# A state-space layer with routed experts on one Trainium2 core: the first chain's banks and steps, the place of gates and logits, and a new order table

## The chip, the core and the metric

One core of a Trainium2 chip. Its engines run side by side, each with its own queue of instructions in a fixed order: TensorE (PE) multiplies into PSUM; VectorE (DVE), ScalarE (ACT) and GpSimd (POOL) work on SBUF, and the first two on PSUM as well; SyncE (SP) starts DMA transfers. Semaphores hold an instruction back until others are done. The metric is the device time of one execution in microseconds, the median of several; lower is better.

## The reference

Per batch (4 of them, 256 steps, hidden size 512), on the layer-normed input `xn`:

```python
u, gate = split(xn @ W_in.T)                    # 1024 channels each
u = silu(causal_conv4(u) + conv_b)
dt, B, C = split(u @ Wx.T, [32, 48])            # 32, 16, 16
dt, B, C = rmsnorm(dt), rmsnorm(B), rmsnorm(C)  # each with its weights
delta = softplus(dt @ Wdt.T + dt_bias)
state = exp(delta * A) * state + delta * u * B  # 16 states, scan over 256 steps
y = (sum(state * C) + u * D) * silu(gate)
s = y @ W_out.T
e = argmax(xn @ gate_w.T + gate_b)              # one of 8 experts
out = x + s * silu(xn @ expert_w[e].T + expert_b[e])
```

All in float32.

## The kernel before

**Tiles.** 128 channels of one batch are a unit (32 units), two units a pair. A unit's scan over 16 states is cut into 4 chunks of 4 states x 256 steps, 128 chunks in all. A chunk q passes through: ACT writes exp(delta * A) into one of two PSUM tiles dA (four activations, `exps`, L643); DVE multiplies w = delta * u with B (`product`, L851; in 25 units POOL does it for chunk 1, L534) and scans (`scan`, L862); POOL multiplies with C (L543); PE sums the states by eight transposes into the bank yp (`sum_states`, L1069, two slots behind the scan). Six state buffers go round. The rows B and C are stored to DRAM and read back broadcast to all partitions (SP).

**Order.** Every engine walks through one plan: slots q = -1 to 133, in each the chunk's own work first and then a list of tasks. Slots -1, 0 and 1 are written out by hand (`at[-1]`, `at[0]`, `at[1]` in `timetable`), the others come from the table `AT` (a slot for each task of a kind) and from `FIRST` (the order of kinds within a slot). An engine takes from a list the tasks that have work for it. Kinds that matter here: LN and LF, layer norm of a token tile (DVE, its power on POOL, L556); T and TA, its transpose (PE) and copy (ACT); U, UA, UC, SU, the projection of a pair (PE), its copy scaled by the last tap (ACT, L732), three more taps (DVE, L896), Silu (ACT, L774); X, XS, XM, XR, XP, XN, the product with Wx, then the norm: Square and a copy to nt (ACT, L742, L743), the mean (PE), plus epsilon (DVE, L1000), Ln and Exp (ACT, L747, L749), four steps (DVE, L1011 to L1015); D, DX, DE, DP, DW, DM, delta of a pair: product (PE), Abs and Relu, Exp and Ln (ACT), sum and w (POOL), copy of w to the PSUM tile wp (ACT); G, GP, GA, SG, a gate's matmul, whole or in four pieces, its copy, its Silu; LG, the logits of one token tile (PE, 8 columns wide); CH, RT, RO, RP, the choice of the expert and the slots of its tokens (DVE, PE); SC, their scatter (POOL); XT, XA, E, EV the experts; Y, B, BA, O, OM, OA the output.

**Banks.** PE's tasks take two PSUM banks mp in turn, each waiting for the one before it in its bank; some take a bank that is idle then (`SPARE_BANKS`). ACT has two function tables, one with Silu and one with Exp and Ln; each Silu outside the first stage stands between two table loads (L684).

**The prologue.** Slot -1 takes the first batch from its input to the first scan: two token tiles, four pairs of U, X, norm, delta. Only half of delta's first pair is needed for chunk 0 (`softplus_first_half`, `first_w`): ACT does Abs, Relu, Exp, Ln of that half, POOL adds (L564), DVE makes w (L966) and the first product, with B from PSUM, where PE spreads it (BB).

## Time and profile before

| | us |
|---|---|
| median of 3 runs (lowest, highest) | 521.33 (520.9, 522.24) |
| the profiled execution | 522.91 |
| its span, first to last instruction | 520.9 |

The page gives busy shares of 94% for DVE, 85% for PE, 82% for POOL and 74% for ACT, and a mean granted clock of TensorE of 0.931. In a row of a timeline the first two numbers are start and duration, in us; the bracket at its end is how long the engine sat idle before it, and what ended that. Merged rows carry their count behind an x.

### The profile page before, as it was taken

The numbers are of one execution on the slowest core, as the hardware profiler recorded it, in microseconds if no ns is written. First come the engines' busy times: TensorE is split into PE (matmuls) and PEld (weight loads), VectorE is DVE, ScalarE is ACT, GpSimd is POOL, SyncE is SP. The second block draws the span as 40 slices with busy tenths as digits, with TensorE's granted clock in tenths as the row PEclk, the third lists the DMA queues.
The fourth block names the chain that finished last, engine by engine and source line by source line (L and its number), as shares of the span: only waits on it lengthen the run. The fifth ranks groups of instructions, "written<-read, shape, count | busy, mean of one in ns | idle before, by whom it ended". The sixth has DMA issues, their size and how long they took to land.

```text
span 520.9 us, 7066 instructions
## 1 busy us (share of the span) xinstructions
PE 441.2 (85%) x2200; PEld 324.2 (62%) x2200; DVE 488.7 (94%) x471; ACT 383.3 (74%) x819; POOL 424.9 (82%) x222
## 2 busy tenths in 40 slices
PE   6999889899888999999976888998894935776886
PEld 6858656557555667556555767667683824675654
DVE  4679889999999999999899999999899999999994
ACT  1568649786997756878998868598996976866550
POOL 2027939999959479898969999999979899999993
PEclk9999699999999999999987798999996777788999
DMA  8729512747258951373046400001205302200002
GB/s 269 276 63 398 209 59 95 269 157 270 84 201 311 363 195 28 141 274 125 20 164 215 170 1 0 1 20 43 60 25 188 135 21 60 60 2 0 22 25 76
DMA packets 21620, 66.38 MB, mean 127 GB/s; under 512 B 2800, under 2 KB 3312, under 8 KB 19408
## 3 DMA queue, kind: packets, MB, share of 16 engines
q1 hardware_dynamic: 18816, 57.73, 31.2%
q0 software_dynamic: 2256, 8.13, 4.4%
q8 instruction: 17, 0.28, 0.2%
q14 instruction: 19, 0.16, 0.1%
q10 hardware_dynamic: 512, 0.09, 0.1%
HBM read 53.74 MB, written 12.19 MB: 127 GB/s over the span
## 4 chain that ended last, share of the span: by engine, by line
DVE 19%; issue 12%; PE 11%; ACT 8%; POOL 5%; DVEq 0%; POOLq 0%; ACTq 0%
DVE st L862 11%; PE mp L1066 7%; DVE st L851 6%; PE yp L1069 4%; POOL st L543 4%; ACT dA L643 4%; ACT L684 2%; DVE ur L896 1%; POOL st L534 1%; ACT ur L774 0%; ACT fg L785 0%; DVE ygt L1036 0%; ACT ur L732 0%; ACT spx L801 0%; ACT dl L801 0%
## 5 line engine op out<-in xcount | busy, mean ns | idle before, releaser
L543 POOL TENSOR_TENSOR st<-st,cb 128x1024 f32<-128x1024 f32 x127 | 297.7, 2360 | 34.0 <-DVE st L862 22.3
L862 DVE TENSOR_TENSOR_SCAN st<-dA,st 128x1024 f32<-128x1024 f32 x128 | 289.9, 2274 | 0.4 <-ACT dA L643 0.3
L643 ACT ACTIVATE dA<-dl,ch 128x255 f32<-128x255 f32 x512 | 212.6, 465 | 49.0 <-DVE st L862 48.6
L1069 PE MATMUL yp<-cst,st 128*128 128x128 f32 x1024 | 141.0, 294 | 21.6 <-POOL st L543 21.6
L1069 PEld LDWEIGHTS yp<-cst,st 128*128 128x128 f32 x1024 | 128.2, 153 | 31.0 <-POOL st L543 27.1
L851 DVE TENSOR_TENSOR st<-wp,bb 128x1024 f32<-128x1024 f32 x102 | 122.0, 1197 | 3.1 <-PE yp L1069 1.6
L1066 PE MATMUL mp<-shared,yd 128*128 128x256 f32 (+1 forms) x224 | 62.4, 433 | 3.1 <-ACT yd L766 1.9
L534 POOL TENSOR_TENSOR st<-wsb,bb 128x1024 f32<-128x1024 f32 x25 | 58.9, 2357 | 0.0
L1066 PE MATMUL mp<-shared,xgt 128*128 128x512 f32 x120 | 54.3, 595 | 1.8 <-ACT dl L801 1.0
L1066 PE MATMUL mp<-xnt,wu 128*128 128x256 f32 x224 | 53.5, 396 | 2.6 <-DVE fg L921 2.3
L1066 PEld LDWEIGHTS mp<-shared,yd 128*128 128x128 f32 x224 | 44.3, 205 | 15.3 <-issue 7.0
L1066 PE MATMUL mp<-wg,xnt 128*128 128x512 f32 x112 | 50.7, 599 | 3.6 <-DVE ur L896 2.2
L1066 PEld LDWEIGHTS mp<-xnt,wu 128*128 128x128 f32 x224 | 43.9, 200 | 10.7 <-DVE fg L921 2.7
L896 DVE SCALAR_TENSOR_TENSOR ur<-mp,ch,ur 128x255 f32<-128x255 f32 (+2 forms) x84 | 33.9, 471 | 4.8 <-ACT ur L732 4.8
L1066 PEld LDWEIGHTS mp<-wg,xnt 128*128 128x128 f32 x112 | 20.4, 190 | 28.1 <-issue 22.2
L684 ACT ACT_TABLE_LOAD x29 | 37.2, 1283 | 0.5
L1066 PEld LDWEIGHTS mp<-shared,xgt 128*128 128x128 f32 x120 | 21.6, 190 | 24.0 <-issue 21.5
L1069 PE MATMUL yp<-cst,ud 128*128 128x128 f32 x64 | 14.2, 307 | 24.0 <-DVE ygt L1036 24.0
L556 POOL TENSOR_TENSOR rstd<-mv,half 128x1 f32<-128x1 f32 x8 | 5.3, 668 | 30.5 <-DVE mv L879 30.5
L1069 PEld LDWEIGHTS yp<-cst,ud 128*128 128x128 f32 x64 | 7.8, 150 | 34.5 <-issue 33.4
L732 ACT ACTIVATE ur<-mp,ch 128x256 f32<-128x256 f32 x28 | 14.2, 556 | 18.3 <-PE mp L1066 18.3
L1066 PE MATMUL mp<-nt,wdt 32*128 32x256 f32 x62 | 19.4, 435 | 7.9 <-DVE fg L1049 4.3
(129 smaller groups left out, 403.1 us busy)
## 6 DMA issues: line engine op xcount, KB each, us to landing
shared<-in_exp_w SPq DMA_DIRECT2D x15, 1024.0 KB, 5.0
bb<-bc_by_state SPq DMA_DIRECT2D x16, 512.0 KB, 4.3
cb<-bc_by_state SPq DMA_DIRECT2D x16, 512.0 KB, 5.7
tokens_by_expert<-xr POOLq DMA_DIRECT2D x1, 3840.0 KB, 14.8
fg<-tokens_by_expert SPq DMA_DIRECT2D x15, 256.0 KB, 5.4
ebr<-in_exp_b SPq DMA_DIRECT2D x15, 256.0 KB, 5.3
expert_rows<-yr SPq DMA_DIRECT2D x15, 256.0 KB, 2.0
shared<-in_x SPq DMA_DIRECT2D x8, 256.0 KB, 6.4
```

What stands on the lines that cost most here:

```text
L534: nc.gpsimd.tensor_tensor(state(q), wsb[:, (i % 2) * STEPS:(i % 2 + 1) * STEPS].unsqueeze(1).broadcast_to([P, NC, STEPS]), bb[:, c * CW:(c ...
L543: nc.gpsimd.tensor_tensor(st[:, q % R_STATE, :], st[:, q % R_STATE, :], cb[:, c * CW:(c + 1) * CW], ALU.mult).then_inc(cm_done, 1)
L556: nc.gpsimd.tensor_tensor(rstd[:, t[1]:t[1] + 1], mv[:, t[1], 1:2], half[:, 0:1], ALU.pow).then_inc(rstd_done, 1)
L643: last = nc.scalar.activation(dA[q % 2][:, n * STEPS + 1:(n + 1) * STEPS], dl[:, i % R_DELTA, 1:STEPS], ACT.Exp, scale=ch[:, j, at:at + 1])
L684: nc.scalar.preload_act_table_set(name)
L732: last = nc.scalar.activation(ur[:, (2 * p + h) % R_U, :], m[:, h * STEPS:(h + 1) * STEPS], ACT.Identity, scale=ch[:, j, TAPS - 1:TAPS], b ...
L851: nc.vector.tensor_tensor(state(q), w[:, (i % 2) * STEPS:(i % 2 + 1) * STEPS].unsqueeze(1).broadcast_to([P, NC, STEPS]), rows.rearrange("p ...
L862: nc.vector.tensor_tensor_scan(st[:, q % R_STATE, :], dA[q % 2][:, :], st[:, q % R_STATE, :], 0.0, ALU.mult, ALU.add).then_inc(scan_done, 1)
L896: ins = nc.vector.scalar_tensor_tensor(out=o[:, k:STEPS], in0=m[:, h * STEPS:(h + 1) * STEPS - k], scalar=ch[:, j, TAPS - 1 - k:TAPS - k], ...
L1066: return nc.tensor.matmul(o, l, r, start=start, stop=stop, skip_group_check=True)
L1069: return nc.tensor.matmul(o, src, ident, is_transpose=True, start=start, stop=stop, skip_group_check=True)
```

## The change

In the prologue: pairs 2 and 3 of U get a bank for each half (`u_bank`), with semaphores for the first halves, so that ACT and DVE begin on one while PE fills the other; the Silu of pair 3 is cut in two; the first normalisations of tiles 4 to 7 move among the convolutions. XR is gone for all batches: XP takes Ln from the bank of XM, with epsilon as its bias (a column of `half`), and in batch 0 the copy to nt comes behind Exp. DVE, not POOL, adds the first half of delta. The exponentials of chunk 0 follow the first half's Ln at once, and the second half's Abs and Relu wait until behind them. Products 1 to 3 read w from SBUF (wsb) and not from wp. Gate tiles 0 and 1 are done whole, with both transposes before them, ahead of all eight logits, which stood between their pieces. The numbers of `AT`, `FIRST`, `B_LOAD_AT` and one of `POOLED_UNITS` are new.

```diff
-    "UC": (5, 5, 7, 22, 34, 37, 40, 53, 68, 81, 83, 84),
+    "UC": (5, 5, 7, 22, 34, 37, 40, 51, 68, 81, 83, 83),
-    "SG": (2, 7, 23, 25, 57, 57, 89, 95),
+    "SG": (1, 7, 23, 24, 56, 56, 89, 95),
...
-              ("U", 0), ("UA", 0), ("UC", 0), ("U", 1), ("UA", 1), ("UC", 1), ("SU", 0),
-              ("U", 2), ("UA", 2), ("UC", 2), ("SU", 1), ("U", 3), ("UA", 3), ("UC", 3), ("T", 2), ("T", 3), ("SU", 2),
-              ("TA", 2), ("TA", 3), ("SU", 3),
-              ("LN", 4), ("LN", 5), ("LF", 4), ("LF", 5), ("X", 0), ("G", 0, 0), ("XS", 0), ("XM", 0), ("XR", 0),
-              ("T", 4), ("T", 5), ("GP", 0, 0, 1), ("GP", 0, 0, 2), ("GP", 0, 0, 3),
-              ("XP", 0), ("TA", 4), ("TA", 5), ("XN", 0), ("LN", 6), ("LN", 7), ("LF", 6), ("CL", 0),
-              ("D", 0), ("BB", 0), ("DX", 0), ("GA", 0, 0), ("DP", 0), ("DW", 0), ("DM", 0)]
-    at[0] = [("T", 6), ("TA", 6), ("LG", 0), ("G", 0, 1), ("LG", 1), ("GP", 0, 1, 1), ("LG", 2), ("GP", 0, 1, 2),
-             ("LG", 3), ("GP", 0, 1, 3), ("T", 7)]
-    at[1] = [("TA", 7), ("GA", 0, 1), ("LG", 4), ("LG", 5), ("LG", 6), ("LG", 7)]
+              ("U", 0), ("UA", 0), ("UC", 0), ("LN", 4), ("U", 1), ("UA", 1), ("UC", 1), ("SU", 0), ("LN", 5),
+              ("U", 2), ("UA", 2), ("UC", 2), ("SU", 1), ("U", 3), ("UA", 3), ("UC", 3), ("SU", 2), ("SU", 3),
+              ("LF", 4), ("LF", 5), ("LN", 6), ("LN", 7),
+              ("X", 0), ("XS", 0), ("T", 2), ("XM", 0), ("XP", 0), ("XN", 0), ("T", 3), ("TA", 2), ("TA", 3),
+              ("T", 4), ("T", 5), ("TA", 4), ("TA", 5), ("G", 0, 0), ("LF", 6), ("LF", 7), ("CL", 0),
+              ("D", 0), ("BB", 0), ("DX", 0), ("DM", 0), ("GP", 0, 0, 1), ("T", 6), ("T", 7), ("TA", 6), ("TA", 7), ("GP", 0, 0, 2), ("GP", 0, 0, 3), ("G", 0, 1), ("GP", 0, 1, 1), ("GP", 0, 1, 2), ("GP", 0, 1, 3),
+              ("DP", 0), ("DW", 0)]
+    at[0] = [("LG", 0), ("LG", 1), ("LG", 2), ("LG", 3), ("LG", 4), ("LG", 5), ("LG", 6), ("LG", 7), ("GA", 0, 0), ("GA", 0, 1)]
+    at[1] = []
...
+        def u_bank(p, h):
+
+            if p == 2:
+                return dA[1][:, 0:STEPS] if h else yp[:, 0:STEPS]
+            if p == 3:
+                return dA[1][:, 2 * STEPS:3 * STEPS] if h else wp[:, 0:STEPS]
+            return bank(("U", p))[:, h * STEPS:(h + 1) * STEPS]
...
                         if p == 0:
-                            pool.wait_ge(log_half, 1)
-                            pool.wait_ge(relu_half, 1)
-                            nc.gpsimd.tensor_tensor(dl[:, 0, :], dl[:, 0, :], spx[:, 0:STEPS], ALU.add).then_inc(delta_half, 1)
                             pool.wait_ge(spl_done, 1)
...
                     if q == 0:
-                        exps(0)
                         softplus_second_half()
...
                     if t == ("DX", 0):
                         softplus_first_half()
+                        exps(0)
                         continue
...
                         nc.scalar.activation(sq[:, :], m[0:SSM, 0:STEPS], ACT.Square).then_inc(sq_done, 1)
-                        nc.scalar.activation(nt[:, :], m[0:SSM, 0:STEPS], ACT.Copy).then_inc(freed["X"], 1)
+                        if b:
+                            nc.scalar.activation(nt[:, :], m[0:SSM, 0:STEPS], ACT.Copy).then_inc(freed["X"], 1)
                     if t[0] == "XP":
 
-                        act.wait_ge(ms_done, n + 1)
-                        nc.scalar.activation(sq[:, :], sq[:, :], ACT.Ln).then_inc(rms_log, 1)
+                        if n == 0:
+                            act.wait_ge(const_half, 2)
+                        act.wait_ge(filled["XM"], n + 1)
+                        nc.scalar.activation(sq[:, :], bank(("XM", t[1]))[0:SSM, 0:STEPS], ACT.Ln,
+                                             bias=half[0:SSM, 1:2]).then_inc(rms_log, 1)
...
+                        if n == 0:
+                            nc.scalar.activation(nt[:, :], bank(("X", 0))[0:SSM, 0:STEPS], ACT.Copy).then_inc(freed["X"], 1)
...
+                    if t == ("SU", 3):
+                        act.wait_ge(conv_half, 1)
+                        nc.scalar.activation(ur[:, 6, :], ur[:, 6, :], ACT.Silu).then_inc(silu_half, 1)
+                        act.wait_ge(freed["U"], 4)
+                        nc.scalar.activation(ur[:, 7, :], ur[:, 7, :], ACT.Silu).then_inc(silu_u, 1)
...
-                if q == 0:
+                if q < CH:
                     dve.wait_ge(w_half, 1)
...
-                w = wp if q else wsb
+                w = wsb if q < CH else wp
...
             def first_w():
 
+                dve.wait_ge(log_half, 1)
+                dve.wait_ge(relu_half, 1)
+                nc.vector.tensor_tensor(dl[:, 0, :], dl[:, 0, :], spx[:, 0:STEPS], ALU.add).then_inc(delta_half, 1)
                 dve.wait_ge(delta_half, 1)
...
-                    if t[0] == "XR":
-                        nc.vector.tensor_scalar(sq[:, :], m[0:SSM, 0:STEPS], RMS_EPS, None, ALU.add).then_inc(ms_done, 1)
```

**ACT, slots 0 to 3.** Before, from the copy of the first w to wp (L690); L653 is `skip` (u * D), L717 TA, L643 the exponentials of a chunk, L755 a gate's copy, L779 its Silu:

```order
L690 ACTIVATE wp<-wsb 128x512
L653 ACTIVATE ud<-ur,ch 128x256
L717 ACTIVATE xnt<-mp 128x4x128
L643 ACTIVATE dA<-dl,ch 128x255 x4
L717 ACTIVATE xnt<-mp 128x4x128
L755 ACTIVATE gt<-yp 128x512
L643 ACTIVATE dA<-dl,ch 128x255 x4
L684 ACT_TABLE_LOAD
L779 ACTIVATE gt<-gt 128x2x512
L684 ACT_TABLE_LOAD
L643 ACTIVATE dA<-dl,ch 128x255 x4
```

In the change, from the same copy (L695 now) on:

```order
L695 ACTIVATE wp<-wsb 128x512
L658 ACTIVATE ud<-ur,ch 128x256
L772 ACTIVATE gt<-yp 128x512
L772 ACTIVATE gt<-mp 128x512
L648 ACTIVATE dA<-dl,ch 128x255 x4
L689 ACT_TABLE_LOAD
L801 ACTIVATE gt<-gt 128x2x512
L689 ACT_TABLE_LOAD
L648 ACTIVATE dA<-dl,ch 128x255 x8
```

The Silu of the gates with its table loads stands behind one group of exponentials (chunk 2), where it stood behind two (chunks 2 and 3); both gate copies stand ahead of chunk 2's, and the two transposed copies have moved further ahead.

**PE, from the last pieces of gate 1 to the U of pairs 4 and 5.** L1066 is a matmul, L1069 a transpose; the right-hand names tell the task: wg gates, gw logits, shared T, wdt D, ud and st the sums, wu U. Before:

```order
L1066 MATMUL mp<-gw,xnt 128x8 x4
L1066 MATMUL yp<-wg,xnt 128x512
L1069 MATMUL mp<-cst,shared 128x128 x4
L1066 MATMUL mp<-gw,xnt 128x8 x16
L1066 MATMUL mp<-nt,wdt 128x256 x2
L1069 MATMUL yp<-cst,ud 128x128 x2
L1069 MATMUL yp<-cst,st 128x128 x16
L1066 MATMUL mp<-xnt,wu 128x256 x16
```

In the change:

```order
L1097 MATMUL mp<-cst,shared 128x128 x8
L1094 MATMUL yp<-wg,xnt 128x512 x2
L1094 MATMUL mp<-wg,xnt 128x512 x4
L1094 MATMUL mp<-gw,xnt 128x8 x32
L1097 MATMUL yp<-cst,ud 128x128 x2
L1097 MATMUL yp<-cst,st 128x128 x16
L1094 MATMUL mp<-nt,wdt 128x256 x2
L1094 MATMUL mp<-xnt,wu 128x256 x16
```

All 32 logit matmuls stand in one run behind the gates, and D of pair 1 behind the two sums.

**PE, around X of batch 2** (ur,wx; ygt is B, xgt an expert's matmul, fg its transposed tokens). Before:

```order
L1066 MATMUL mp<-shared,xgt 128x512 x4
L1069 MATMUL mp<-cst,fg 128x128 x4
L1069 MATMUL yp<-cst,st 128x128 x8
L1066 MATMUL mp<-ur,wx 64x256 x8
L1069 MATMUL mp<-cst,ygt 128x128 x4
```

In the change:

```order
L1094 MATMUL mp<-shared,xgt 128x512 x4
L1097 MATMUL yp<-cst,st 128x128 x8
L1094 MATMUL mp<-ur,wx 64x256 x8
L1097 MATMUL mp<-cst,fg 128x128 x4
L1097 MATMUL yp<-cst,st 128x128 x8
L1097 MATMUL mp<-cst,ygt 128x128 x4
```

X stands ahead of the transposed tokens and of one sum more, and no longer right ahead of B.

## Rows read from the trace of the kernel before

**Rows 1.** The page: busy time of the engines, share of the span, instructions.

```profile
PE 441.2 (85%) x2200; PEld 324.2 (62%) x2200; DVE 488.7 (94%) x471; ACT 383.3 (74%) x819; POOL 424.9 (82%) x222
```

**Rows 2.** Timeline of DVE: start us, us, instruction, count [idle before <- releaser].

```profile
24.69 2.43 DVE L896 SCALAR_TENSOR_TENSOR ur<-wp,ch,ur 128x255 f32<-128x255 f32 x6 [1.02 <-ACT ur L732]
...
33.37 0.48 DVE L1015 SCALAR_TENSOR_TENSOR nt<-mp,lnw,nt 64x256 f32<-64x256 f32 x1
...
37.44 0.43 DVE L966 TENSOR_TENSOR wsb<-dl,ur 128x256 f32<-128x256 f32 x1 [1.06 <-POOL dl L564]
37.97 1.22 DVE L851 TENSOR_TENSOR st<-wsb,dA 128x1024 f32<-128x1024 f32 x1
...
39.30 2.29 DVE L862 TENSOR_TENSOR_SCAN st<-dA,st 128x1024 f32<-128x1024 f32 x1
...
51.25 2.28 DVE L862 TENSOR_TENSOR_SCAN st<-dA,st 128x1024 f32<-128x1024 f32 x1
...
54.95 2.28 DVE L862 TENSOR_TENSOR_SCAN st<-dA,st 128x1024 f32<-128x1024 f32 x1
...
62.80 2.43 DVE L896 SCALAR_TENSOR_TENSOR ur<-mp,ch,ur 128x255 f32<-128x255 f32 x6 [1.14 <-ACT ur L732]
66.25 2.43 DVE L896 SCALAR_TENSOR_TENSOR ur<-mp,ch,ur 128x255 f32<-128x255 f32 x6 [1.01 <-ACT ur L732]
```

**Rows 3.** Timeline of ACT, first 55 us.

```profile
27.15 0.63 ACT L774 ACTIVATE ur<-ur 128x512 f32<-128x512 f32 x1 [1.07 <-DVE ur L896]
28.95 0.38 ACT L742 ACTIVATE sq<-mp 64x256 f32<-64x256 f32 x1 [1.17 <-PE mp L1066]
...
29.61 1.28 ACT L684 ACT_TABLE_LOAD   x1
31.03 0.42 ACT L747 ACTIVATE sq<-sq 64x256 f32<-64x256 f32 x1
...
34.80 0.47 ACT L659 ACTIVATE spx<-mp,ch 128x256 f32<-128x256 f32 x1 [1.95 <-PE mp L1066]
...
35.98 0.42 ACT L668 ACTIVATE spx<-spx 128x256 f32<-128x256 f32 x1
...
37.50 1.67 ACT L643 ACTIVATE dA<-dl,ch 128x255 f32<-128x255 f32 x4
...
45.19 0.60 ACT L717 ACTIVATE xnt<-mp 128x512 f32<-128x512 f32 x1 [0.47 <-PE mp L1069]
...
46.94 1.67 ACT L643 ACTIVATE dA<-dl,ch 128x255 f32<-128x255 f32 x4 [0.67 <-DVE st L862]
...
52.30 1.67 ACT L643 ACTIVATE dA<-dl,ch 128x255 f32<-128x255 f32 x4
```

**Rows 4.** Timeline of TensorE (PE), first 65 us; two rows for each float32 matmul.

```profile
9.47 7.16 PE L1066 MATMUL mp<-xnt,wu 128*128 128x256 f32 x32
...
31.40 2.74 PE L1066 MATMUL yp<-wg,xnt 128*128 128x512 f32 x6
...
44.99 3.64 PE L1066 MATMUL mp<-gw,xnt 128*128 128x8 f32 x32
...
49.88 2.93 PE L1069 MATMUL yp<-cst,st 128*128 128x128 f32 x16
55.09 9.99 PE L1066 MATMUL mp<-xnt,wu 128*128 128x256 f32 x32 [2.27 <-DVE fg L921]
```

**Rows 5.** Timeline of POOL, the first delta.

```profile
36.69 0.72 POOL L564 TENSOR_TENSOR dl<-dl,spx 128x256 f32<-128x256 f32 x1
```

**Rows 6.** Windows view: stretch, us; busy of PE, PEld, DVE, ACT, POOL; PEclk; DMA.

```profile
50.00:51.00 1.00, 1.00 (x10) 1.00 (x9) 1.00 (x2) 0.99 (x1) 0.64 (x1) 0.80 1.02 401
```

**Rows 7.** Groups of DVE by shape: the four XR steps.

```profile
L1000 DVE TENSOR_SCALAR sq<-mp 64x256 f32<-64x256 f32 x4 | 1.6, 404 | 0.1
```

**Rows 8.** Timelines of DVE (first row) and PE (second) at 250 us.

```profile
258.28 0.43 DVE L1036 TENSOR_TENSOR ygt<-yp,gt 128x256 f32<-128x256 f32 x1 [1.65 <-PE mp L1069]
...
253.89 3.67 PE L1066 MATMUL mp<-ur,wx 128*64 128x256 f32 x16
```

75 lines of the change are left out of this document (48 added, 27 removed), and 69 rows, old and new, of the table AT.

## The prediction, made before the changed kernel ran

> **What bounds the kernel now.** I read the page first: VectorE (DVE) is busy for 488.7 of 520.9 us [rows 1]. So the time is DVE's instructions plus its idle stretches, and an edit pays if it takes work from DVE, or ends one of its waits sooner with nothing else arriving late there. The timeline of DVE [rows 2] shows two regimes. Until the first scan (L862, at 39.30) DVE runs a chain of small steps with waits between them, and the first scan ends that prologue. After it, DVE goes from scan to product to scan with few gaps; two of the largest are the waits ahead of the convolutions at 62.80 (1.14 us) and 66.25 (1.01 us). The timeline of ACT [rows 3] shows what the prologue waits for, TensorE's [rows 4] what the two convolutions wait for.
>
> The sum is made against the profiled execution (522.91 us, 2.0 above its span); the median of the runs is 521.33. I apply the difference to the median. About 0.3%, 1.56 us, is what a measurement can tell from no change.
>
> **The prologue, step by step.** (a) Convolution 3. Before, it waits until both halves of its pair are copied by ACT (the 1.02 us in the row at 24.69). Now pairs 2 and 3 have a bank for each half; the first half is copied early, and its first tap follows convolution 2 at once (24.69 - 1.02 = 23.67). Only the second half's tap waits, for one copy and not two (0.5 of the 1.02 us): it starts near 24.2 in place of 24.69, and five more taps of 0.405 (2.43/6) end near 26.2 instead of 27.12. (b) The last Silu, one of 0.63 us, becomes two of about 0.4, the first beside the last tap, and only one of the eight X tiles is left to multiply after the second. From Silu start to Square was 28.95 - 27.15 = 1.80 us; now about 26.3 to 27.4. So Square starts near 27.4, 1.55 us earlier. (c) Square is 0.38, and then comes the table load of 1.28, at once, since the copy to nt moved behind. It ends near 29.1, and the log follows. Before, the table ended at 30.89 (29.61 + 1.28) and the log came at 31.03, held by DVE's XR: taking the log from PSUM, with the epsilon as bias, buys 0.14, as the table is late next. The log is 1.9 earlier. From log to the norm's end it was 33.85 - 31.03 = 2.82; the nt copy now stands between Exp and the first norm step, which waits for it, an estimated 0.25 more (Square's 0.38 less the overlap of two activations). The norm ends near 32.15 instead of 33.85, 1.7 earlier. (d) From there to the first Abs it was 34.80 - 33.85 = 0.95, so Abs at 33.1, and its Log ends 1.60 later (36.40 - 34.80), at 34.7. Before, the sum with Relu was POOL's: queued behind a normalisation's power, 0.72 long [rows 5], so that DVE's w started 1.04 us after the Log. Now DVE does it, in about 0.43 (w's own duration, the same shape) and w starts 0.5 after the Log: 35.2 instead of 37.44. (e) From w to scan 0 it was 39.30 - 37.44 = 1.86, so scan 0 at 37.1. The exponentials of chunk 0 start when delta is there, at 35.25, and not after a gate copy, and end with the product. **Scan 0 is 2.2 us earlier.** The second normalisation of the last tile pair moves ahead of it into DVE's idle time, covered by the wait for the Log.
>
> **What is late next.** ACT. Between the exponentials of chunk 0 (37.50) and those of chunk 4 (52.30) ACT now has 14.80 us, of which it waits 0.47 + 0.67. In the new order the stretch from chunk 0's exponentials to chunk 3's loses those waits and chunk 3's own 1.64, and gains Abs and Relu of the second half (two of 0.47 that overlap, 0.73) and gate copy 0 (about 0.5): 13.25. That puts chunk 3's exponentials at 48.5, since the Silu of the gates with its two table loads now stands ahead of them and not ahead of chunk 4's. They end at 50.2, and scan 3, which was at 51.25, waits for them. Scan 4 follows it by 3.70 (54.95 - 51.25; the routing choice stands between), near 54.0: of the 2.2 us only 0.95 is left there.
>
> Gate 1's last piece ends near 42.4, before ACT comes to its copy, so nothing. Products 1 to 3 now read w from SBUF; B's loads start with nt's store, which comes earlier as the norm does. Chunk 0's product reads wsb already, in 1.22 us (37.97), beside an idle POOL; that is the low end, no cost. No DVE instruction with two SBUF operands stands beside a working POOL in these rows; the high end is that POOL's add (0.72 long, ready some 0.3 us after product 1 starts) waits for products 1 and 2, 1.95 us; the copy to wp and all of ACT behind it come as much later, and scan 4 near 55.95. I take the low end, and keep both. The Trainium skill, page "SBUF — State Buffer", section "Who interferes with whom", speaks against the change here: such an instruction of VectorE and one of GpSimd that reads SBUF exclude each other. By that rule scan 4 would come at 55.95, the second convolution (below) 0.35 later than I take, and the sum would be 517.5 instead of 517.2; no row here shows it.
>
> **The two convolutions at 62.80 and 66.25** are where the prologue is settled, because two chains meet there. DVE's: scan 4 to the second convolution is 66.25 - 54.95 - 1.14 - 1.01 = 9.15 us of work, so DVE alone is there at 63.15 (or 65.1). TensorE's: the eight logits end at 48.63 (44.99 + 3.64), 14.78 after the norm. Now three gate pieces more stand ahead of them (2.74), so they end at 32.15 + 14.78 + 2.74 = 49.7. Then come two sums and D of pair 1. Before, all of them took 4.2 us (48.63 to 49.88 + 2.93), the last 2.2 at half clock: a mean of 0.80 in the microsecond from 50 [rows 6] is 0.6 us at full clock and 0.4 at half, so it fell at 50.6. All at full clock it would be 3.1 and all at half 6.2: they end between 52.8 and 55.9. The U matmuls of pairs 4 and 5 start after that and after the choice, which ends as scan 4 starts, at 54.0. They took 9.99 us, most of it at half clock; the same 32 rows took 7.16 at 9.47, at full clock. With U from 55.5 and the clock mostly back, they end near 63.6, and the second convolution follows 1.17 later (66.25 - 65.08): **near 64.75, 1.5 us earlier than before.** The bounds are 63.15 (3.1 earlier) and, with the logits at half clock too, some 4.5 later.
>
> **The rest.** The three later XR are gone: 3 x 0.404 [rows 7], of which DVE saves the start-to-start part, about 0.33 each: 1.0 us. Of the waits later on, one I can follow: the y product at 258.28 waits 1.65 us for transposes of TensorE, which stand right behind X of batch 2 (253.89 to 257.56) [rows 8]. X moves one slot earlier, before the transposed tokens, so this wait goes: 1.65. The other moves of the table are by a slot or two; I cost them at nothing, as DVE covers them, and keep plus or minus 2 us, about the size of the two largest waits shown here. POOL's scatters 4 to 7 now stand together ahead of the multiply of chunk 8; six state buffers let DVE run ahead of it, so nothing. The tail keeps its order but for one pair of transposes that stands behind two sums instead of ahead of them: nothing.
>
> **Sum:** 1.5 + 1.0 + 1.65 = 4.15 us, 521.33 - 4.1 = **517.2**.
>
> **The rivals.** First, the clock does not fall among the logits. The granted clock fell at 50.6 [rows 6] with TensorE busy all through that microsecond; since the gate pieces it had done logits, D of pair 1 and sums. So I expect the same behind eight logits in a row. If it stays at 2.4 GHz and does not fall to 1.2, U starts at 54.1, ends at 61.3, and DVE is the bound: 3.1 + 1.0 + 1.65, 515.6 us. The Trainium skill, page "TensorE: Matmul & The Clock Gate", Part 1, would give this: it puts the fall behind an idle stretch, and here is none until after the logits. The row speaks against it; 17%.
>
> Second, **slower**: the logits run at half clock. They follow the gates now without a gate piece between them, 64 rows of 0.114 us (3.64/32). If the clock falls halfway, the other half takes twice as long, 3.6 us more; the sums and D run at half clock (6.2), U starts near 59.5 and takes 9.99, and the second convolution comes at 70.7, 4.5 late. Then 4.5 - 1.0 - 1.65 is +1.85: 523.2. The point from which it decides is U's start: later than about 57, all gain is gone there. For it speaks the row at 50 us; against it that the last four logits (44.99 to 48.63) ran at full clock to their end. 12%.
>
> Third, the table gives it back: most kinds of task move by a slot, each move can put a task behind one that waits, and two or three new waits of DVE of the size of the 1.0 to 1.65 seen now are 3 us: 520.2, no change that can be told. 23%. That the log from PSUM does nothing is no rival, it is in the sum.
>
> **How the numbers follow.** The forecast has 48%. Faster by over 0.3% (below 519.8): nearly all of the forecast and the first rival, 0.65. Same: the third rival, 0.23. Slower: the second, 0.12. The range leaves out the second rival and the last of the first with other waits gone too: 514.4 to 521.3.
>
> **What would show it.** Right: scan 0 at 37.1; the log right behind the table load; scan 3 waiting for ACT some 2 us; the second convolution near 64.75 with little wait; no wait at the y product near 255; three XR less. Wrong: products 1 and 2 longer than 1.3 us or POOL's first add waiting for them; a granted clock at half from before 48 us; a scan 4 later than 55; new waits of DVE over 1 us between 75 and 505 us.

## The result, and the profile after

The changed kernel took 523.4 us, the median of 10 runs (521.2 to 525.04), against 520.91 of the kernel before (10 runs, 519.16 to 522.3): a ratio of 1.0046 with a 95% interval of 1.0024 to 1.0068. It is slower by about half a per cent (0.2% in a second timing, below). The profiled execution took 524.62 us, with a span of 522.8. The page's line of engines, which answers to [rows 1]:

```profile
PE 442.1 (85%) x2200; PEld 330.1 (63%) x2200; DVE 489.1 (94%) x468; ACT 383.6 (73%) x820; POOL 425.4 (81%) x222
```

DVE is busy for as long as before (489.1 us and 488.7) in a span that is 1.9 us longer: it waits more. The timeline of DVE shows where (it answers to [rows 2]; products 1 and 2, at 38.77 and 39.88, are read in a window each, as a wider one merges them):

```profile
29.91 0.42 DVE L1039 SCALAR_TENSOR_TENSOR mp<-mp,sq 64x256 f32<-64x256 f32 x1 [1.27 <-ACT nt L766]
...
31.29 0.48 DVE L1043 SCALAR_TENSOR_TENSOR nt<-mp,lnw,nt 64x256 f32<-64x256 f32 x1
...
34.24 0.42 DVE L993 TENSOR_TENSOR dl<-dl,spx 128x256 f32<-128x256 f32 x1 [1.49 <-ACT spx L673]
34.70 0.42 DVE L996 TENSOR_TENSOR wsb<-dl,ur 128x256 f32<-128x256 f32 x1
...
36.56 2.29 DVE L884 TENSOR_TENSOR_SCAN st<-dA,st 128x1024 f32<-128x1024 f32 x1
38.77 1.20 DVE L873 TENSOR_TENSOR st<-wsb,bb 128x1024 f32<-128x1024 f32 x1
39.88 1.75 DVE L873 TENSOR_TENSOR st<-wsb,bb 128x1024 f32<-128x1024 f32 x1
...
43.75 1.85 DVE L873 TENSOR_TENSOR st<-wsb,bb 128x1024 f32<-128x1024 f32 x1
...
51.24 2.29 DVE L884 TENSOR_TENSOR_SCAN st<-dA,st 128x1024 f32<-128x1024 f32 x1 [1.95 <-ACT dA L648]
...
54.95 2.28 DVE L884 TENSOR_TENSOR_SCAN st<-dA,st 128x1024 f32<-128x1024 f32 x1
...
65.12 2.43 DVE L921 SCALAR_TENSOR_TENSOR ur<-mp,ch,ur 128x255 f32<-128x255 f32 x6 [3.48 <-ACT ur L743]
68.57 2.42 DVE L921 SCALAR_TENSOR_TENSOR ur<-mp,ch,ur 128x255 f32<-128x255 f32 x6 [1.02 <-ACT ur L743]
```

The prologue did what it was made for. The norm ends at 31.77 instead of 33.85, DVE adds delta itself, and scan 0 comes at 36.56 instead of 39.30: 2.74 us won. By scan 4 all of it is gone: 54.95, as before to the hundredth. Products 2 and 3 last 1.75 and 1.85 us, where a product from wp takes 1.20, and scan 3 waits 1.95 us for ACT. Scan 1, which no longer waits for the copy to wp, is still 3.08 us ahead; the lead goes behind it. Then the fifth convolution waits 3.48 us and the sixth starts at 68.57 instead of 66.25: 2.3 us lost. The reason of that one is in TensorE's timeline (it answers to [rows 4]):

```profile
38.41 3.60 PE L1094 MATMUL mp<-wg,xnt 128*128 128x512 f32 x8
41.85 11.07 PE L1094 MATMUL mp<-gw,xnt 128*128 128x8 f32 x64
...
53.23 3.62 PE L1097 MATMUL yp<-cst,st 128*128 128x128 f32 x16
56.78 2.07 PE L1094 MATMUL mp<-nt,wdt 32*128 32x256 f32 x4
58.78 8.62 PE L1094 MATMUL mp<-xnt,wu 128*128 128x256 f32 x32
```

The 64 rows of logits last 11.07 us, where 0.114 each would be 7.3, and U of pairs 4 and 5 starts at 58.78 instead of 55.09. TensorE has no idle gap between 36 and 67 us. The windows view (stretch; busy of PE, PEld, DVE, ACT, POOL; then the granted clock) shows why the logits are long:

```profile
43.00:44.00 1.00, 1.00 (x12) 1.00 (x11) 1.00 (x2) 1.00 (x3) 1.00 (x1) 1.00 1.06 434
44.00:45.00 1.00, 1.00 (x10) 1.00 (x9) 1.00 (x1) 1.00 (x4) 1.00 (x2) 0.84 1.00 410
45.00:46.00 1.00, 1.00 (x7) 1.00 (x6) 0.72 (x2) 0.98 (x4) 0.98 (x2) 0.50 0.78 315
...
61.00:62.00 1.00, 1.00 (x4) 0.81 (x3) 0.65 (x1) 0.99 (x3) 0.29 (x1) 0.62 0.39 150
```

The granted clock falls from 1.0 (2.4 GHz) to 0.5 (1.2 GHz) at 44.7, within the logits, with TensorE busy in every part of these microseconds, and comes back at 61.8. Added up over all microseconds from 40 to 78, as twice what the granted clock lacks to 1, 17.1 us run at half clock, against 10.2 before.

ACT and POOL at the start of the scans (they answer to [rows 3] and [rows 5]):

```profile
26.90 0.38 ACT L753 ACTIVATE sq<-mp 64x256 f32<-64x256 f32 x1 [0.78 <-PE mp L1094]
27.30 1.28 ACT L689 ACT_TABLE_LOAD   x1
28.59 0.47 ACT L761 ACTIVATE sq<-mp,half 64x256 f32<-64x256 f32 x1
...
42.31 0.60 ACT L695 ACTIVATE wp<-wsb 128x512 f32<-128x512 f32 x1 [1.73 <-POOL wsb L584]
...
44.20 1.66 ACT L648 ACTIVATE dA<-dl,ch 128x255 f32<-128x255 f32 x4
45.87 1.28 ACT L689 ACT_TABLE_LOAD   x1
47.17 1.06 ACT L801 ACTIVATE gt<-gt 128x1024 f32<-128x1024 f32 x1
48.24 1.28 ACT L689 ACT_TABLE_LOAD   x1
49.54 3.26 ACT L648 ACTIVATE dA<-dl,ch 128x255 f32<-128x255 f32 x8
```

```profile
39.10 1.45 POOL L572 TENSOR_TENSOR dl<-dl,spx 128x256 f32<-128x256 f32 x1 [9.88 <-ACT spx L673]
40.62 1.59 POOL L584 TENSOR_TENSOR wsb<-dl,ur 128x256 f32<-128x256 f32 x1
```

POOL's add and multiply of the first pair take 1.45 and 1.59 us, where each took 0.72 before. They and the products from SBUF take turns: the add, begun beside product 1, ends 0.59 us after it; product 2 ends 1.08 after the add; the multiply ends 0.58 after product 2; product 3 ends 1.08 after POOL's multiply with C (42.17 to 44.52). Whichever starts second ends a little less than its own length (0.72 and 1.20) after the first has ended. The copy to wp (42.31) waits for POOL's two. Behind it stand chunk 2's exponentials, the Silu between two table loads, and only then, at 49.54, chunk 3's.

From the sixth convolution on, the scans of the two traces can be set against each other. Scan 8 is 2.32 us late, scan 74 is 0.10 early, the last scan is 1.95 late. So the new table wins 2.4 us up to slot 74 and loses 2.05 behind it. The wait of the y product [rows 8] is gone, as are three XR; of the 2.05, 1.24 go between scans 74 and 82, most of it in waits of under 0.5 us each, which no run here looks into. The largest new wait of DVE is this one, on rows of B for batch 3:

```profile
404.01 1.22 DVE L873 TENSOR_TENSOR st<-wp,bb 128x1024 f32<-128x1024 f32 x1 [1.51 <-DMA bb<-bc_by_state]
```

### The profile page after: what moved, and what is told of

Same layout as the page of the kernel before. It is cut to its first block, busy times and chain, and to the rows that moved or that the text cites. A ratio compares the mean times of both kernels' runs of the same rounds, so it can differ in the third digit from the quotient of the medians.

```text
span 522.8 us, 7064 instructions
## 1 busy us (share of the span) xinstructions
PE 442.1 (85%) x2200; PEld 330.1 (63%) x2200; DVE 489.1 (94%) x468; ACT 383.6 (73%) x820; POOL 425.4 (81%) x222
## 4 chain that ended last, share of the span: by engine, by line
PE 40%; issue 17%; DVE 17%; POOL 15%; ACT 9%; DMA 1%; DVEq 0%; SPq 0%; POOLq 0%; ACTq 0%
PE mp L1094 24%; PE yp L1097 12%; POOL st L551 10%; DVE st L884 9%; DVE st L873 4%; ACT dA L648 4%; POOL st L542 2%; ACT L689 2%; POOL tokens_by_expert L600 1%; DVE ur L921 1%; PE mp L1097 1%; PE yp L1094 1%; DMA ch<-in_chan 1%; PE dA L1094 1%; POOL dl L577 1%
## 5 line engine op out<-in xcount | busy, mean ns | idle before, releaser
L1097 PE MATMUL yp<-cst,st 128*128 128x128 f32 x1024 | 143.0, 297 | 9.9 <-POOL st L551 9.9
L1097 PEld LDWEIGHTS yp<-cst,st 128*128 128x128 f32 x1024 | 131.8, 156 | 18.8 <-POOL st L551 12.8
L873 DVE TENSOR_TENSOR st<-wp,bb 128x1024 f32<-128x1024 f32 x99 | 118.3, 1195 | 4.3 <-issue 1.7
L1094 PE MATMUL mp<-shared,yd 128*128 128x256 f32 (+1 forms) x224 | 61.2, 427 | 1.2 <-DVE gt L1077 0.8
L1094 PE MATMUL mp<-wg,xnt 128*128 128x512 f32 x120 | 53.6, 595 | 2.2 <-DVE ur L921 2.2
L1094 PE MATMUL mp<-xnt,wu 128*128 128x256 f32 x224 | 51.9, 388 | 0.0
L1094 PEld LDWEIGHTS mp<-xnt,wu 128*128 128x128 f32 x224 | 42.8, 195 | 7.4 <-issue 1.1
L1094 PEld LDWEIGHTS mp<-wg,xnt 128*128 128x128 f32 x120 | 22.2, 190 | 28.6 <-issue 23.9
L577 POOL TENSOR_TENSOR dl<-dl,spx 128x512 f32<-128x512 f32 x15 | 19.1, 1271 | 6.5 <-ACT spx L840 6.5
```

The source lines that it names most:

```text
L577: nc.gpsimd.tensor_tensor(d, d, spx[:, :], ALU.add).then_inc(delta_done, 1)
L873: nc.vector.tensor_tensor(state(q), w[:, (i % 2) * STEPS:(i % 2 + 1) * STEPS].unsqueeze(1).broadcast_to([P, NC, STEPS]), rows.rearrange("p ...
L1094: return nc.tensor.matmul(o, l, r, start=start, stop=stop, skip_group_check=True)
L1097: return nc.tensor.matmul(o, src, ident, is_transpose=True, start=start, stop=stop, skip_group_check=True)
```

## The experiments

Theory 1: eight logits in one run cost TensorE its clock, and what runs at half clock behind them makes U late. Rival A: ACT's order (the Silu ahead of chunk 3's exponentials). Rival B: w read from SBUF beside POOL's work. Every kernel was timed beside the kernel before on the same chip. The executions of one kernel differ by 3 to 8 us, in one case by 11, so the landmarks of the traces are read beside the medians; a table of them stands at the end of this section. Each landmark is one execution's. That of the kernel before is of a slow one (522.91 us, where its medians lie between 520.85 and 521.76), which can flatter the kernels set against it by up to two microseconds.

**The logits among the gate pieces again.**

```diff
-    at[0] = [("LG", 0), ("LG", 1), ("LG", 2), ("LG", 3), ("LG", 4), ("LG", 5), ("LG", 6), ("LG", 7), ("GA", 0, 0), ("GA", 0, 1)]
-    at[1] = []
+    at[0] = [("LG", 0), ("G", 0, 1), ("LG", 1), ("GP", 0, 1, 1), ("LG", 2), ("GP", 0, 1, 2), ("LG", 3), ("GP", 0, 1, 3),
+             ("LG", 4), ("LG", 5), ("LG", 6), ("LG", 7), ("GA", 0, 0)]
+    at[1] = [("GA", 0, 1)]
```

> The changed kernel with one thing put back: the first four logits stand again between the four pieces of gate tile 1, the last four behind them (gate tile 1's copy by ScalarE one slot later, as it is finished later). Theory 1 (the run of eight logits costs TensorE its clock, and its half-clock work makes the fifth input projection late): the granted clock stays near 1.0 until about 49 us, logits end near 49 instead of 52.9, the fifth projection starts near 55.1 (released by the expert choice on VectorE) instead of 58.8, its convolution starts near 62.8 instead of 65.1 and the sixth near 66.3 instead of 68.6; time 2.3 us under the changed kernel, near 521. Rival A (ScalarE's order or the shared SBUF traffic makes the start late): the convolutions stay within 0.5 us of 65.1 and 68.6, time within 0.5 us of the changed kernel.

522.59 us, ratio 1.0009 (0.9993 to 1.0025). The half clock begins at 49.2 and not at 44.7; U starts when the choice is done, and the sixth convolution comes 2.9 us earlier than in the changed kernel:

```profile
45.61 3.63 PE L1095 MATMUL mp<-gw,xnt 128*128 128x8 f32 x32
...
55.64 8.86 PE L1095 MATMUL mp<-xnt,wu 128*128 128x256 f32 x32 [1.66 <-DVE fg L949]
```

```profile
51.79 2.29 DVE L885 TENSOR_TENSOR_SCAN st<-dA,st 128x1024 f32<-128x1024 f32 x1 [2.68 <-ACT dA L649]
...
62.22 2.43 DVE L922 SCALAR_TENSOR_TENSOR ur<-mp,ch,ur 128x255 f32<-128x255 f32 x6
65.66 2.43 DVE L922 SCALAR_TENSOR_TENSOR ur<-mp,ch,ur 128x255 f32<-128x255 f32 x6 [1.01 <-ACT ur L744]
```

The last four logits take 3.63 us, full clock, and the fifth convolution does not wait at all, though scan 3 waits longer than in the changed kernel. That is theory 1's forecast within 0.7 us; of the 2.9 us the medians show 1.9 (0.37%) against the changed kernel's first timing and 0.6 against its second (below). But that second timing's profile, with the order unchanged, has the sixth convolution at 65.62 too: two profiles alone do not show that the order moved it.

**Products 1 to 3 from wp again.**

```diff
-                w = wsb if q < CH else wp
+                w = wp if q else wsb
```

> The changed kernel with products 1 to 3 reading w from its PSUM copy again. Rival B (two SBUF operands on VectorE beside GpSimd's own work are what costs): products 1 to 3 return to 1.2 us each, GpSimd's add and multiply of the first pair from 1.45 and 1.59 to 0.72 each, the copy of w at about 40.8 instead of 42.3, and the time falls by 1 us or more, to 522.4 or less. Theory 1: the rows return as said, scan 3 comes at 50.5 or so instead of 51.2 and scan 4 near 54.2, but the wait at the fifth convolution grows by the same, it starts at 65.1 as in the changed kernel; time within 0.4 us of the changed kernel (about 523.3).

522.89 us, ratio 1.0025 (1.0004 to 1.0047). POOL's timeline:

```profile
39.34 0.73 POOL L572 TENSOR_TENSOR dl<-dl,spx 128x256 f32<-128x256 f32 x1 [9.88 <-ACT spx L673]
40.15 0.73 POOL L584 TENSOR_TENSOR wsb<-dl,ur 128x256 f32<-128x256 f32 x1
```

The two steps take 0.73 us each and the products 1.20 to 1.23, so reading w from SBUF beside POOL did hold up both engines. Products 1 and 2 now wait 2.58 us for the copy and scan 1 comes at 43.94 instead of 41.55; yet scan 3 comes at 50.57, before the changed kernel's 51.24, as ACT is no longer late. What the reading from SBUF wins at scan 1 is lost by scan 3. The landmark of theory 1 (65.1 for the fifth convolution) missed: it came at 62.68, as this execution had 10.2 us at half clock and not 17.1. The median can't tell it from the changed kernel.

**The first Silu of the gates in slot 2** (`"SG": (2, 7, ...` for `(1, 7, ...`).

> The changed kernel with the first Silu of the gates in slot 2 again (behind the exps of chunk 3) instead of slot 1. Rival A (the order on ScalarE costs): scan 3 no longer waits 1.95 us, it starts near 49.3 instead of 51.2, and the time falls by 1.5 to 2 us, to about 521.6. Theory 1: scan 3 starts near 49.3 and scan 4 near 53.5 instead of 54.95, but the wait at the fifth convolution grows from 3.5 to about 5 us and it starts at 65.1 as in the changed kernel; time within 0.4 us of the changed kernel (about 523.3).

522.7 us, ratio 1.0021 (1.0 to 1.0043).

```profile
49.48 2.28 DVE L884 TENSOR_TENSOR_SCAN st<-dA,st 128x1024 f32<-128x1024 f32 x1
...
53.42 2.28 DVE L884 TENSOR_TENSOR_SCAN st<-dA,st 128x1024 f32<-128x1024 f32 x1
...
65.45 2.43 DVE L921 SCALAR_TENSOR_TENSOR ur<-mp,ch,ur 128x255 f32<-128x255 f32 x6 [5.32 <-ACT ur L743]
```

Scan 3 no longer waits and scan 4 is 1.5 us earlier; the fifth convolution waits 5.32 us instead of 3.48 and starts where it did. Rival A is right on the wait and wrong on its price, as theory 1 says: with U late, the wait only moves. (17.1 us at half clock again, so in this pair of profiles the clock is alike.)

**The kernel before, with its gate tile 1 whole ahead of all eight logits.**

```diff
-    at[0] = [("T", 6), ("TA", 6), ("LG", 0), ("G", 0, 1), ("LG", 1), ("GP", 0, 1, 1), ("LG", 2), ("GP", 0, 1, 2),
-             ("LG", 3), ("GP", 0, 1, 3), ("T", 7)]
-    at[1] = [("TA", 7), ("GA", 0, 1), ("LG", 4), ("LG", 5), ("LG", 6), ("LG", 7)]
+    at[0] = [("T", 6), ("TA", 6), ("G", 0, 1), ("GP", 0, 1, 1), ("GP", 0, 1, 2), ("GP", 0, 1, 3), ("T", 7)]
+    at[1] = [("TA", 7), ("GA", 0, 1), ("LG", 0), ("LG", 1), ("LG", 2), ("LG", 3), ("LG", 4), ("LG", 5), ("LG", 6), ("LG", 7)]
```

> The kernel before with one thing of the change: gate tile 1 whole first, then all eight logits in one run. Theory 1: the granted clock falls to 0.5 some microseconds into the logits, they take about 11 us instead of 7.3, the fifth projection starts near 59 instead of 55.1, the fifth convolution near 65 instead of 62.8 and the sixth near 68.5 instead of 66.3; time 2 us over the kernel before, about 523. Rivals A and B (the order on ScalarE, the shared traffic): nothing of theirs is in this kernel, so its convolutions stay at 62.8 and 66.3 and the time at 520.9 within 0.5 us.

524.75 us, ratio 1.0067 (1.0044 to 1.0089), and the sixth convolution at 68.03.

```profile
42.98 11.06 PE L1065 MATMUL mp<-gw,xnt 128*128 128x8 f32 x64 [0.42 <-ACT xnt L716]
...
59.80 7.07 PE L1065 MATMUL mp<-xnt,wu 128*128 128x256 f32 x32
```

This one part of the change makes the old kernel slower by more than the whole change does. Nothing of rivals A and B is in it. It is the clearest run of all: at 0.114 us a row the logits would end near 50.3 instead of 54, and the choice of the expert would not wait for them, as it does here (0.88 us).

**A wide matmul ahead of each matmul of the logits.** With these 32 inside the sums of the logits the kernel does not compute the reference's result; the time behind the choice of experts may be that of another routing.

```diff
+                            mm(m[:, 2 * P:3 * P], ident, ident, True, True)
                             last = mm(m[:, n * EXPERTS:(n + 1) * EXPERTS], xnt[:, k, n * P:(n + 1) * P],
```

> The changed kernel with one more matmul, 128 columns wide and of no use to the result, ahead of each of the 32 matmuls of the logits (32 of them, into columns of the same bank that nobody reads). Theory 1 as now put (it is the long run of 8-column matmuls, with TensorE busy all the time, after which the clock is taken away): the granted clock stays above 0.9 from 42 to 53 us though more work is done; logits and additions together take 32 x (0.11 + 0.11 + 0.22) or so = 14 us at full clock and end near 56; the fifth projection starts near 60, so the time is no better than the changed kernel's, 523 to 525. Rival (the clock falls for another reason at this place, by total work or by time): the clock falls to 0.5 near 45 us all the same, the run takes over 20 us and the fifth convolution comes near 73; time 530 or more.

523.56 us. The granted clock is 1.0 in every microsecond from 24 to 71. The logits with their additions take 14.4 us (41.68 to 56.03), U runs at full clock, and the sixth convolution comes at 67.37, ahead of the changed kernel's first profile (68.57) although TensorE did some 7 us more. The other executions agree: the mean granted clocks of all 11 make 58.4 us at half clock over the whole span, against 69.4 in 34 of the kernel before (estimates: the span, times twice what the mean clock lacks to 1).

**Two wide matmuls ahead of each logit** (of its four matmuls), 16 in all, outside the sums.

> The changed kernel with two 128-column matmuls of no use ahead of each of the eight logits (16 in all; the result is the reference's, as they stand between whole logits). Theory 1 (narrow matmuls in a run cost the clock): no fall before 55 us; logits from 42 to 52 or 53, the projections at full clock, sixth convolution between 65 and 66.5; median 0.5 to 1.5 us under the changed kernel's, 522 to 522.5, though TensorE does 3 us more. Rival (the clock falls by its own in this stretch, whatever runs): half clock from 44 to 47 on, logits end near 58, sixth convolution at 69 or later, median 524.5 or more.

528.19 us, ratio 1.014 (1.011 to 1.0171). A miss: the clock fell at 46.4 all the same and stayed at half for 23.9 us. So wide matmuls in the run don't keep the clock as such; the run got longer, and so did the stretch. Theory 1 is left with the orders that were run, and nothing here says what would have been enough.

**The loads of B for batch 3 in the old slots** (`(29, 29, 29, 31)` for `(28, 29, 25, 30)` in `B_LOAD_AT`).

> The changed kernel with the loads of B for the fourth batch at the kernel before's slots (29, 29, 29, 31 instead of 28, 29, 25, 30), nothing else. Theory (SyncE's queue is in order: the load of chunk 2, put first, waits there for product 94 and holds the load of chunk 0 behind it): the 1.51 us wait of the product at 404 us for its rows of B goes, and the last scan comes 1.3 to 1.5 us earlier against the sixth convolution than in the changed kernel; time about 1.4 us less. Rival (another input is as late): another wait of a microsecond or more takes its place, time the same within 0.4 us.

520.61 us, ratio 1.0002 (0.9979 to 1.0025). The timeline of SyncE's queue, of the changed kernel and then of this one:

```profile
385.82 0.43 SPq L432 DMA_DIRECT2D bc_by_state<-nt  x1
397.06 3.63 SPq L443 DMA_DIRECT2D bb<-bc_by_state  x4
```

```profile
382.18 0.51 SPq L432 DMA_DIRECT2D bc_by_state<-nt  x1
387.45 9.61 SPq L443 DMA_DIRECT2D bb<-bc_by_state  x4
```

The first load of B starts 5.3 us after the store of its rows, where it took 11.2: chunk 2's load, listed for slot 25, no longer stands at the head of the queue waiting for a product that is done only later. The wait of 1.51 us is gone, and from scan 90 to the last this kernel loses nothing (2.82 us ahead of the kernel before, then 2.88; the changed kernel lost 1.13 there). From scan 8 to the last it gains 1.3 us on the kernel before, where the changed kernel gained 0.4: 0.9 better, where 1.3 to 1.5 were expected. This execution had 6.8 us at half clock, so not all of its time is the loads'.

**Sums of these parts.** Logits among the gates and the Silu in slot 2:

> The changed kernel with both: the first four logits among the gate pieces and the first Silu of the gates in slot 2. Theory 1 with what the first runs showed (with the clock kept, the fifth projection is released by the expert choice behind scan 3, and scan 3 by ScalarE's Silu): scan 3 near 49.3 without a wait, the choice ends near 53.4, the fifth projection starts near 53.8 instead of 55.6, the sixth convolution near 64 instead of 65.7; time 1.5 to 2 us under the kernel with the logits alone put back. Rival (the two gains are the same microseconds): the sixth convolution stays within 0.5 us of 65.7 and the time of that kernel's.

521.81 us, ratio 1.0004 (0.9983 to 1.0024). Scan 3 at 49.38, but this execution had the clock at half at 36 us already and again for 6.8 us from 48.5, so the sixth convolution came at 65.25. Inconclusive against 65.66. The same with the old table from slot 75 on:

> The logits among the gates, the Silu in slot 2, and the kernel before's table (tasks, order within a slot, loads of B, GpSimd's units) from slot 75 on; the changed kernel's prologue and its table up to slot 74 stay. Expected from the offsets of the scans: 2.5 us ahead of the kernel before at the sixth convolution (clock kept, Silu moved), 2.1 more by slot 74 (the changed kernel's own gain there), nothing lost after it: 4 to 5 us under the kernel before, near 517. If the late table only fits with its own early part, half of that is lost again behind slot 75: 519.

520.2 us, ratio 0.9966 (0.9943 to 0.9988): faster than both kernels, if less than expected. Between the tables 1.7 us were lost (scan 74 at -3.37, scan 82 at -1.69 against the kernel before), of which the changed kernel loses 1.24 in the same place. The two parts with the loads of B, and the new table kept, timed twice:

> The changed kernel with the first four logits among the pieces of gate tile 1, the first Silu in slot 2 and the loads of B put back, its own table otherwise. Both theories agree on the sum of what the single runs gave: the sixth convolution near 65.3 and 0.7 us lost by the table between slots 74 and 126 instead of 2; time 2 to 2.5 us under the kernel before, near 519. Four logits still stand in one run, so theory 1 expects a short stretch at half clock between 48 and 56 us here and none in the even mix; the rival expects the two alike.

> The kernel with the first four logits among the gate pieces, the Silu in slot 2 and the loads of B put back, once more, for a second profile and more times. Theory 1 (the mix shortens the half-clock stretch, four logits in a run still stand at its end): a stretch at half clock between 0 and 10 us from 48 us on, sixth convolution between 63.5 and 66, median 519.5 to 521, ratio to the kernel before 0.996 to 0.999. If the draw of the execution is all there is, the stretch is as long as with the run of eight (10 us or more in most) and the ratio is that of the kernel with the loads alone put back, 1.000.

521.26 us, ratio 0.9995 (0.9967 to 1.0024), and 519.07 us, ratio 0.9978 (0.9958 to 0.9998), with spans of 517.0 and 516.6. Both profiles have no half clock at all between 24 and 81 us, though four logits still stand in one run, which theory 1 had expected to cost a short stretch. The first profile is of the fastest of six executions (518.81 us). In the second:

```profile
46.06 3.63 PE L1095 MATMUL mp<-gw,xnt 128*128 128x8 f32 x32
...
53.31 3.72 PE L1095 MATMUL mp<-xnt,wu 128*128 128x256 f32 x16 [0.55 <-DVE fg L949]
57.27 3.72 PE L1095 MATMUL mp<-xnt,wu 128*128 128x256 f32 x16 [0.24 <-ACT dl L824]
```

```profile
49.48 2.27 DVE L885 TENSOR_TENSOR_SCAN st<-dA,st 128x1024 f32<-128x1024 f32 x1
...
61.02 4.76 DVE L922 SCALAR_TENSOR_TENSOR ur<-mp,ch,ur 128x255 f32<-128x255 f32 x12 [0.51 <-PE mp L1095]
```

Both projections take 3.72 us and the twelve taps follow one another. This is what the prologue, with these two edits, is worth when the clock stays: the sixth convolution near 63.4, 2.8 us ahead of the kernel before's profile, which had 10.2 us at half clock.

**The logits spread evenly** (the second gate's copy and the Silu later, the loads of B put back), and the same with product 3 from wp:

```diff
+    at[0] = [("LG", 0), ("GP", 0, 0, 2), ("LG", 1), ("GP", 0, 0, 3), ("LG", 2), ("G", 0, 1), ("LG", 3), ("LG", 4),
+             ("GP", 0, 1, 1), ("LG", 5), ("GP", 0, 1, 2), ("LG", 6), ("GP", 0, 1, 3), ("LG", 7), ("GA", 0, 0)]
```

> The changed kernel with the logits spread evenly between the last two pieces of gate tile 0 and the four of gate tile 1 (never more than two logits in a row), the second gate copy and the first Silu of the gates in slots 2 and 3 instead of 0 and 1, and the loads of B of the fourth batch as in the kernel with the loads put back. Theory 1 (long runs of 8-column matmuls cost the clock, with wide ones between they don't): the granted clock is 1.0 from 40 to 50 us; the logits end near 49, the choice ends near 53.3, the fifth projection starts near 54 at full clock and takes 7.2 us with the sixth, the sixth convolution starts near 62.6 to 63.5, some 3 us ahead of the kernel before's 66.25; time 4 us under the kernel before (517.4). Rival (the clock falls here in any order, as the additions and the wait for the choice are still there): half clock somewhere in 44 to 60, the sixth convolution at 65 or later, time 519 to 521.

> The even mix with product 3 reading w from its PSUM copy again (the copy is done at about 43, the product starts near 44). Rival B (two SBUF operands beside GpSimd's work): product 3 takes 1.2 us instead of 1.43 to 1.85, scan 2 comes 0.2 to 0.6 us earlier, scan 3 too, and the time falls by 0.3 to 0.6 us against the even mix. Theory 1: scan 2 or 3 then waits for ScalarE and the gain is at most 0.3 us, under what the runs can tell.

521.32 us, ratio 0.9988 (0.9972 to 1.0004), and 521.56 us, ratio 1.0019 (0.9978 to 1.0061). TensorE's order is the same in both. In the first, the fastest of its six executions, the clock stayed until 59.3, and in the second it fell at 46.2 for 10.2 us. The fall of the first came behind a wait:

```profile
58.40 5.41 PE L1096 MATMUL mp<-xnt,wu 128*128 128x256 f32 x16 [1.88 <-ACT dl L825]
```

So the even mix is no safeguard, and my expectation of it failed. Product 3 does return to 1.19 us, and scan 2 then waits 0.46 us for ACT: nothing won.

**The changed kernel again.**

> The changed kernel itself once more, unchanged, beside the others on one chip. Theory 1 as the profiles now have it (the clock falls within the run of logits in every execution, near 44 to 47 us, and how long it stays at half differs from one execution to the next, 9 to 17 us in the four profiles with this run of logits): it falls again between 44 and 47 us and the sixth convolution starts between 64.5 and 69; median 522.5 to 523.5, ratio to the kernel before 1.002 to 1.005. If the clock stays at 1.0 through the logits here, theory 1 falls.

522.97 us, ratio 1.0020 (1.0 to 1.0041). The clock falls at 46.3, in the logits again, for 10.2 us this time, and the sixth convolution comes at 65.62, inside the range given.

**The logits behind the projections.**

> The changed kernel with the fifth and sixth projection right behind the gates and all eight logits behind their convolutions (choice and routing three slots later, the first five expert tiles and the second gate Silu up to three slots later, the loads of B put back). Theory 1 (the half clock of the logits harms because the projections stand behind it): the projections run from 42 to 49 us at full clock, their convolutions follow scan 2 and scan 3 with no wait over 0.5 us, the clock falls within the logits near 60 all the same and harms nobody; scan 6 starts 3 to 4 us ahead of the kernel before's less what the choice has moved behind it; at scan 10 the lead is 3 us or more, against 2.3 us behind in the changed kernel's first profile; time 3 to 4 us under the kernel before, near 518. Rival (ScalarE is the bound of this stretch whatever TensorE does): scans 4 to 8 wait for exps or for the product's w by 3 us in all and the lead at scan 10 is under 1 us.

556.96 us, ratio 1.0717. Right for the first 56 us only:

```profile
42.20 7.07 PE L1095 MATMUL mp<-xnt,wu 128*128 128x256 f32 x32
...
56.56 13.27 PE L1095 MATMUL mp<-gw,xnt 128*128 128x8 f32 x64 [2.37 <-DVE ur L922]
```

```profile
49.57 2.42 DVE L922 SCALAR_TENSOR_TENSOR ur<-mp,ch,ur 128x255 f32<-128x255 f32 x6
...
54.10 2.40 DVE L922 SCALAR_TENSOR_TENSOR ur<-mp,ch,ur 128x255 f32<-128x255 f32 x6
```

U runs at full clock, neither convolution waits, and the clock falls again within the logits (from 57.2 on, 17.1 us) where they no longer stand ahead of U; here an idle stretch of 2.37 us stands right before them, so this fall can't be put down to the logits alone. Scan 10 is 8.2 us late, where a lead of 3 was expected: now the next gates, the next pair and the choice stand behind the logits, and the expert tiles with them: waits of up to 5.65 us follow until 176 us, and by then the scans are 35 us late. The table behind was not fitted to it, so its time says nothing of the order itself.

The landmarks, each from one profile:

| kernel | us at half clock, 40 to 78 | sixth convolution at | span |
|---|---|---|---|
| before | 10.2 | 66.25 | 520.9 |
| changed | 17.1 | 68.57 | 522.8 |
| changed, again | 10.2 | 65.62 | 519.5 |
| products from wp | 10.2 | 65.56 | 520.4 |
| Silu in slot 2 | 17.1 | 68.89 | 523.7 |
| loads of B | 6.8 | 64.69 | 518.0 |
| before, logits last | 13.7 | 68.03 | 522.4 |
| logits among gates | 6.8 | 65.66 | 521.3 |
| and Silu | 6.8 | 65.25 | 520.7 |
| and old late table | 6.8 | 65.41 | 518.7 |
| and loads of B (twice) | 0, 0 | 63.5, 63.4 | 517.0, 516.6 |
| even mix | 3.4 | 64.96 | 518.0 |
| even mix, product 3 | 10.2 | 67.19 | 519.9 |
| wide ahead of each matmul | 0 | 67.37 | 521.7 |
| two wide ahead of each logit | 23.9 | 75.68 | 529.8 |
| logits behind projections | 17.1 | 54.10 | 554.1 |

With eight logits in a run ahead of U (six profiles) the clock fell in every one, for 12.5 us on average (6.8 to 17.1); with logits among the gates (eight, with the kernel before) for 5.5 on average (0 to 10.2). Two of these eight (the Silu, and the old late table) ran at half for 3.4 us more from 34.8 on, ahead of any logit; with them the average is 6.4. Among the five with the changed prologue and the run of eight, a microsecond more at half clock puts the sixth convolution 0.4 us later ((68.7 - 64.7) / (17.1 - 6.8)). Over whole executions the difference is small: by the same estimate from the mean clocks, 72.1 and 71.4 us at half for the two timings of the changed kernel (10 and 6 executions), 69.0 and 70.7 for the kernel before (34 and 11). So the 6.9 us between the first two rows of the table overstate it.

## Why the prediction was wrong

The forecast was 517.2 and faster; it came out as the second rival, in its place: U's start at 58.8 lay beyond its point of decision (57). That its price fits too, 523.2 against 523.4 measured, is luck. It had put the sixth convolution 4.5 us late and the table at nothing; the first profile has the convolution 2.3 late and the table losing 2.05 behind slot 74.

- **(a) to (e), the prologue:** right, and half a microsecond better than said (scan 0 at 36.56, forecast 37.1). The log follows the table load at once (28.58 to 28.59). The delta that DVE adds itself starts 0.03 us after the Log.
- **ACT is late next:** right in kind; scan 3 waits 1.95 us where "some 2" was said. The size was off: chunk 3's exponentials start at 49.54, not 48.5, as the copy to wp waits 1.73 us for POOL.
- **Products from SBUF at no cost:** wrong. I took the low end of a range whose high end I had named. Product 1 took 1.20 us beside POOL's add, and product 2 took 1.75, beyond the 1.3 set as the sign. The trace agrees with the Trainium skill ("SBUF — State Buffer", "Who interferes with whom"), by which such a pair exclude each other: POOL's two steps end 0.59 and 0.58 us after the product ahead of them, products 2 and 3 each 1.08 after POOL's instruction, a little less than their own lengths. As scan 0 came 0.54 us earlier than said, the two ends of the range stand for a scan 4 at 53.5 and 55.4 here; it came at 54.95, nearer the high one. With ACT's order this is why scan 4 stayed there: with either of the two put back it comes earlier (53.42 with the Silu in slot 2, 54.27 with products from wp). What this is worth in time isn't shown, as what is behind was waiting for U.
- **The two convolutions:** this is the step that failed. "The logits end at 49.7" counted 14.78 us from the norm as they had run before, at full clock, with gate pieces between the first four. In one run they lost the clock after 3 us and ended at 52.9; sums, D and a part of U ran at half clock as well. I gave this 12%, because the four last logits had kept the clock before. The profile had a sign: the fall at 50.6 [rows 6] came 2.0 us behind the last of those four, with TensorE busy. Of the 1.5 us earlier that I summed, the first profile shows 2.3 later, the second 0.6 earlier; the 64.75 that I forecast is what one of five profiles with this prologue and this run of logits shows, the one with 6.8 us at half clock.
- **The rule behind the first rival** (the Trainium skill, "TensorE: Matmul & The Clock Gate", Part 1: the fall comes behind an idle stretch) does not account for this fall: TensorE has no idle stretch between 29.8 us and the fall at 44.7. Three other falls do come within a microsecond of an idle stretch of 1.7 to 2.4 us: the logits among the gates at 56.0, the even mix at 59.3, the logits behind the projections at 57.2. The same section says that the moment at which the clock rises differs from run to run; here the length at half clock differs too, 6.8 to 17.1 us in six profiles.
- **The later XR and the y product:** right; both are gone, and the scans show 2.4 us won up to slot 74 (forecast 2.65 for the whole), 1.36 of it from scan 50 to 60, where the y product stands. **The rest of the table at nothing:** wrong by 2.05 us behind slot 74, about the 2 that I allowed: 1.24 up to scan 82, and behind scan 90 one load in SyncE's queue (a wait of 1.51 us, part of which is given back elsewhere). This is the third rival's mechanism; it had 23%, and came on top of the second.

What is shown and what is not: moving the logits behind the gates costs the kernel before 0.67%, clear of noise, and in its profile the logits and what is behind them run at half clock. That the run of narrow matmuls is what takes the clock rests on all profiles with such a run and on the one kernel with a wide matmul ahead of each; the two wide ones ahead of each logit, the even mix and the falls from 34.8 on do not fit so simple a rule. What stays open: what makes the clock fall, why an execution loses it for 7 us and the next for 17 with the same order, and whether the even mix keeps it more often. One profile for each kernel can't tell.
